# Four graph layers with residual norms on one core: the left operand of the scores in two column pieces, in the banks of the turned probabilities

## The chip, the cores and the metric

One NeuronCore of a Trainium2 chip runs the kernel. The metric is the device time of one execution in microseconds (us), as the median of several runs. Four compute engines work side by side, each in the order of its own instruction list: PE (TensorE, matmuls; its weight loads are shown as PEld), DVE (VectorE), ACT (ScalarE) and POOL (GpSimd). SP (SyncE) issues DMAs. An instruction waits on semaphores that other engines raise. SBUF is the working memory of 128 partitions, PSUM the memory in which matmuls accumulate, 8 banks of 512 fp32 columns.

## The reference

`x` is (16, 512, 64), `adj` is (512, 512). Each of four graph layers is followed by a residual sum and a layer norm:

```python
x = _layernorm(x + _L0_gnn_ref(x, 0, L0_gnn_net_params, adj), axis=-1)
x = _layernorm(x + _L1_gnn_ref(x, adj, L1_gnn_Wh, L1_gnn_bh, L1_gnn_W_out, L1_gnn_b_out), axis=-1)
x = _layernorm(x + _L2_gnn_ref(x, adj, adj, L2_gnn_weight, L2_gnn_bias), axis=-1)
x = _layernorm(x + _L3_gnn_ref(x, adj, L3_gnn_weight_self, L3_gnn_weight_neighbor, L3_gnn_bias), axis=-1)
```

The change lies in L1, an attention over the graph with 8 heads of width 128, whose heads are joined and go through the same layer once more with `W_out`:

```python
def gat_layer(x, graph, W, b):
    h = x @ W
    s = jnp.einsum('bnd,bmd->bnm', h, h) * graph
    s = jnp.where(s == 0.0, NEG_INF, s)
    a = jax.nn.softmax(s, axis=2)
    return jnp.einsum('bnm,bmd->bnd', a, h) + b
```

## The kernel before

**Stages.** L0 with the layer norm of the first 8 graphs (to about 87 us of the profile), the attention heads (to about 915), the attention's output layer (to about 1030), then L2 and L3.

**A unit.** In the head stage a unit `u` is one pair of heads of one graph: 8 graph pairs (`it`) x 8 units = 64. The output layer has 8 units more, each a pair of graphs. A unit has 4 blocks `l` of 128 rows of scores; each block gives a [128, 512] matrix for each of the two members `e` of the pair. The scores h h^T are written as x (W W^T) x^T: `left` makes (W W^T) x^T for both heads, and `scores` multiplies it with x^T. Products are done in fp16 with a high and a low part of each operand, so a product is three matmuls ("ways").

**The steps of a unit, in the order of the data** (line numbers of the profile):
- `left` (PE, L1201 to L1203): three matmuls of 512 columns, weights `GH`, `GL` (64 partitions), into bank 4 (`bU`). In the output layer `sum_h2` (L1211, L1212) takes its place.
- `left_high` (ACT, L633) and `left_low` (DVE, L918) read the bank into `YH` and `YL`.
- `scores` (PE): the mask (L1234, four matmuls) and the product (L1244, six), in pairs that use the upper and the lower 64 rows of PE's array.
- `scale_max` (DVE, L945): scores times the graph, with the row maxima; `negate` (POOL, L480); `exps` (ACT, L640); `recip` (DVE, L956); `norm` (POOL, L486, two operations).
- Two of the four blocks go on as fp32: `turn` (PE, L1261, 16 transposes) writes them into banks 2 and 3, `probs_low` (ACT, L657) and `probs_high` (DVE, L964) copy them out. The other two go as fp16 high and low parts (`high_0` L649, `low_0` L925, `halves_2` L496 and L499) through transposing DMAs (`send`, L324).
- `times_values` (PE, L1279 and L1288): probabilities times x, into bank 4. `u_high` (ACT, L662) and `u_low` (DVE, L969) read it.
- `head_out` (PE, L1300), `cat_small` (ACT, L669), `cat` (DVE, L976), `add_h2` (PE, L1310), and once a graph `keep_high` (ACT, L676) and `keep_low` (DVE, L983).
- At the start of a graph POOL prepares x: `double` (L466, L468) and `values` (L474).
- In the output layer `rows` (PE, L1319, L1320) makes the values, also in bank 4; `rows_sb` (ACT, L682, L683) and `rows_low` (DVE, L932) read them; `take_u` (ACT, L688), `rows_out` (PE, L1328), `take_out` (DVE, L988), `leaky` (DVE, L997), `add_x` (POOL, L505).

**The order.** The table `LAG` gives each step a number. The program of the stage is a list of slots, one for each block: the step `name` of block or unit index i stands in slot i (or 4 i) + int(LAG[name]), and the fraction sorts the steps of one slot. Each engine gets the steps that are its own, in that order; it does not wait for a slot of another engine, only for semaphores. The norm of graphs 8 to 15 (`later_*`: sum, square, variance, root, inverse; L784 to L794, L574, L822, L578, L832 to L842) is put in between for units 1 to 4, that of the first half after L1 (`early_*`) between units 4 and 5 of the output layer and the steps behind them. A square root on ACT (L578) takes a table load ahead of it and one behind it for the next exponential.

**Bank 4** is used in turn by `left`, `times_values` and `rows`. So `left` waits for `u_low` of an earlier unit, and `times_values` and `rows` wait for `left_low` of a later one.

## Time and profile before

| | |
|---|---|
| median of 3 runs | 1169.26 us (1168.3 to 1172.66) |
| the profiled execution | 1165.15 us, of which the span from first to last instruction is 1163.4 |
| PE busy | 1019.5 us, 88% |
| PE weight loads busy | 562.6 us, 48% |
| DVE busy | 943.8 us, 81% |
| ACT busy | 824.9 us, 71% |
| POOL busy | 860.8 us, 74% |
| chain that ended last, by engine | PE 34%, DVE 22%, POOL 20%, issue 11%, ACT 11% |
| mean granted TensorE clock | 0.98 of 2.4 GHz |

How to read it: the profile is one execution. Busy shares add up all stages; what a stage is bound by shows in its waits, "waiter <- releaser", and in the order of time of all engines side by side. A matmul's duration in a row is the time from its start to its modelled end; matmuls overlap, so the cost of one in a row of several is the distance of their starts.

### The profile page before, as it was taken

The page shows a single profiled execution, that of the slowest core. Times are in us where ns is not written, and L with a number is a line of the kernel's source. Part 1 is how long each engine was busy: PE and PEld are TensorE (multiplying, and loading weights), DVE is VectorE, ACT ScalarE, POOL GpSimd, SP SyncE. Part 2 cuts the span into 40 slices and gives each one's busy share as a digit, 9 for nine tenths or more (in the row PEclk, how much of TensorE's full clock was granted, in tenths as well). Part 3 has the DMA queues.
Part 4 walks back from the last instruction along what each step waited for, and adds up shares of the span by engine and source line. Part 5 has one row for each costly group of instructions (what it writes and reads, how often), then busy time and mean ns, then how long its engine had stood idle before and what let it go on. Part 6 is the DMA issues. An engine that isn't in the chain of part 4 may idle for free.

```text
span 1163.4 us, 29101 instructions
## 1 busy us (share of the span) xinstructions
PE 1019.5 (88%) x10216; PEld 562.6 (48%) x10216; DVE 943.8 (81%) x2275; ACT 824.9 (71%) x1848; POOL 860.8 (74%) x1271
## 2 busy tenths in 40 slices
PE   6986888999999899899999999999899988579986
PEld 5542444445445444444444445454454555366544
DVE  3458988988889898898988989898899878767665
ACT  4346898888878787788887888788788777622322
POOL 3035878888888988889888888888888889921241
PEclk9998999999999999999999999999999999989998
DMA  6001344444443434434434434434434343200012
GB/s 149 1 10 44 76 78 87 96 88 95 89 92 83 101 87 92 97 83 93 100 83 101 92 83 95 95 82 96 101 75 101 83 74 74 64 10 1 1 28 46
DMA packets 343697, 88.02 MB, mean 76 GB/s; under 512 B 342016, under 2 KB 343040, under 8 KB 343552
## 3 DMA queue, kind: packets, MB, share of 16 engines
q1 hardware_dynamic: 343552, 86.16, 34.8%
q8 instruction: 82, 1.34, 0.5%
q14 instruction: 63, 0.52, 0.2%
HBM read 4.33 MB, written 2.10 MB: 6 GB/s over the span
## 4 chain that ended last, share of the span: by engine, by line
PE 34%; DVE 22%; POOL 20%; issue 11%; ACT 11%; SPq 1%; DVEq 0%; DMA 0%; ACTq 0%; POOLq 0%
POOL arena L486 11%; PE PS L1143 7%; ACT arena L640 7%; DVE arena L945 6%; DVE arena L976 5%; PE PS L1279 5%; PE PS L1244 4%; PE PS L1310 4%; POOL arena L499 4%; PE PS L1112 4%; PE PS L1261 3%; PE PS L1288 3%; PE PS L1234 3%; POOL negm L480 2%; POOL arena L496 2%
## 5 line engine op out<-in xcount | busy, mean ns | idle before, releaser
L640 ACT ACTIVATE arena<-arena,negm 128x512 f32<-128x512 f32 x576 | 409.2, 713 | 154.5 <-POOL negm L480 152.1
L486 POOL TENSOR_SCALAR arena<-arena,rinv 128x512 f32<-128x512 f32 x576 | 426.9, 741 | 82.8 <-DVE rinv L956 41.0
L945 DVE CUSTOM_DVE_ANT_0 arena<-PS,ADJX 128x512 f32<-128x512 f32 x576 | 372.2, 684 | 1.2 <-issue 0.6
L1244 PE MATMUL PS<-arena 64*128 64x512 f16 x1728 | 237.9, 381 | 0.0
L1234 PE MATMUL PS<-MASK,IM 64*128 64x512 bf16 x1152 | 175.1, 382 | 34.7 <-DVE mx L945 33.2
L499 POOL TENSOR_TENSOR arena<-arena 128x512 f16<-128x512 f32 x144 | 165.0, 1166 | 5.8
L1279 PE MATMUL PS<-arena 128*64 128x256 f32 x1152 | 141.9, 388 | 11.3 <-DVE arena L932 6.3
L1244 PEld LDWEIGHTS PS<-arena 64*128 64x128 f16 x1728 | 86.5, 95 | 103.5 <-issue 4.5
L480 POOL TENSOR_TENSOR negm<-zero,mx 128x2 f32<-128x2 f32 x288 | 98.4, 342 | 40.2 <-DVE mx L945 19.2
L1261 PEld LDWEIGHTS PS<-ident,arena 64*128 64x128 f32 x2304 | 84.3, 140 | 87.7 <-issue 87.7
L1261 PE MATMUL PS<-ident,arena 64*128 64x64 f32 x2304 | 103.4, 230 | 15.7 <-POOL arena L486 15.6
L1279 PEld LDWEIGHTS PS<-arena 128*64 128x64 f32 x1152 | 79.4, 138 | 71.8 <-issue 42.9
L640 ACT ACTIVATION_READ_ACCUMULATOR arena<-arena,negm 128x1 f32 x576 | 109.1, 189 | 0.0
L1288 PE MATMUL PS<-arena 128*64 128x256 f16 x1728 | 106.9, 273 | 0.0
L1143 PE MATMUL PS<-arena,ATh 128*128 128x512 f16 x320 | 96.4, 383 | 9.9 <-DVE arena L757 9.9
L964 DVE COPY arena<-PS 128x512 f32<-128x512 f32 x144 | 98.7, 685 | 6.4 <-PE PS L1261 6.0
L1288 PEld LDWEIGHTS PS<-arena 128*64 128x64 f16 x1728 | 96.1, 110 | 11.9 <-issue 0.4
L925 DVE TENSOR_TENSOR arena<-arena 128x1024 f16<-128x1024 f32 x72 | 96.6, 1342 | 0.8 <-ACT arena L649 0.8
L976 DVE SCALAR_TENSOR_TENSOR arena<-PS,bhP,arena 128x512 f32<-128x512 f32 x128 | 90.2, 746 | 3.0 <-ACT arena L669 1.1
L657 ACT ACTIVATE arena<-PS 128x512 f32<-128x512 f32 x144 | 84.2, 584 | 7.9 <-PE PS L1261 5.7
L1234 PEld LDWEIGHTS PS<-MASK,IM 64*128 64x128 bf16 x1152 | 45.7, 96 | 88.2 <-DVE mx L945 67.1
L956 DVE RECIPROCAL rinv<-rsum 128x2 f32<-128x2 f32 x288 | 46.7, 162 | 51.1 <-PE PS L1244 39.0
(136 smaller groups left out, 1467.7 us busy)
## 6 DMA issues: line engine op xcount, KB each, us to landing
arena<-arena SPq DMA_TRANSPOSE x320, 2.8
X<-in_x_dram SPq DMA_DIRECT2D x8, 256.0 KB, 4.9
out_dram<-X SPq DMA_DIRECT2D x8, 256.0 KB, 2.6
arena<-in_adj_dram SPq DMA_DIRECT2D x1, 1024.0 KB, 8.3
arena<-in_L_gnn_Wh_dram SPq DMA_DIRECT2D x2, 256.0 KB, 3.4
arena<-in_L_gnn_W_out_dram SPq DMA_DIRECT2D x1, 256.0 KB, 3.5
arena<-in_L_gnn_weight_dram SPq DMA_DIRECT2D x2, 80.0 KB, 3.0
arena<-in_L_gnn_net_params_dram SPq DMA_DIRECT2D x2, 32.0 KB, 2.4
```

The source lines that it names most:

```text
L480: pool.tensor_tensor(negm[:, r, :], zero[:, :], mx[:, r, :], ALU.subtract).then_inc(S["s_neg"], 1)
L486: last = pool.tensor_scalar(E[:, r, e, :], E[:, r, e, :], rinv[:, r, e:e + 1], P_SCALE, ALU.mult, ALU.mult)
L499: last = pool.tensor_tensor(P16[:, u % 2, 1, 1, e, :], E[:, r, e, :], P16[:, u % 2, 1, 0, e, :], ALU.subtract)
L640: last = act.activation(E[:, r, e, :], E[:, r, e, :], ACT.Exp, bias=negm[:, r, e:e + 1], accum_out=rsum[:, r, e:e + 1])
L945: dve.tensor_tensor_reduce(out=E[:, r, e, :], in0=scores_of(l)[e], in1=ADJX[:, l % NB, :], scale=1.0, scalar=-3.0e38, op0=ALU.mult, op1=AL ...
L976: dve.scalar_tensor_tensor(C32[:, u % 2, e, :], product_of(u)[e], bhP[:, h:h + 1], CS[:, e, :], ALU.add, ALU.max).then_inc(S["c_sb"], 1)
L1143: last = pe.matmul(of_bank(m), left[:, j, P * i:P * i + P], right[:, q, j, halfc(c)], start=(k == 0), stop=(k == 3 * NB - 1))
L1234: pe.matmul(bS[e], IM[r, F - F * h:F - F * h + P], MASK[r, i, h, :], start=(h == 0), stop=False, tile_position=(F * e, 0))
L1244: last = pe.matmul(bS[e], left_part[r, u % 2, block], right, start=False, stop=(way == 2), tile_position=(F * e, 0))
L1261: last = pe.transpose(turned(h)[:, j, e, :], E[rows, r, e, P * j:P * j + P], ident[rows, rows], tile_position=(F * h, 0))
L1279: pe.matmul(columns[HALF_ROWS[e], 1], v, PT[:, u % 2, e, j], start=(j == 0), stop=(j == NB - 1), tile_position=(0, F * e))
L1288: last = pe.matmul(columns[HALF_ROWS[e], 0], v, PT16[:, u % 2, part_p, e, j], start=(j == 0 and way == 0), stop=(j == NB - 1 and way == 2) ...
```

## The change

- `left` makes the 512 columns as two pieces of 256: piece 0 from the upper 64 partitions of weights and x into bank 2, piece 1 from the lower 64 into bank 3. Six matmuls in three pairs take the place of three. For this `GH` and `GL` are filled on all 128 partitions. `sum_h2` writes the two pieces as well, with eight matmuls of 256 columns for four of 512.
- `left_high` and `left_low` read the two half banks.
- Waits: `left` and `sum_h2` wait for the copies of the turn before them (`p_low`, `p_high`) instead of `u_lo`; `turn` waits in addition for `left_low` of the operands made before it; `times_values` and `rows` wait for `u_lo` of the unit before instead of `left_low`.
- All numbers of `LAG` are new.

```diff
-    "left": 1.85, "scores": 4.05, "turn": 8.0, "times_values": 12.35, "add_h2": 14.8,
-    "head_out": 13.3, "rows": 11.0,
-
-    "later_square": 1.4, "later_root": 12.45, "early_square": 17.35, "early_root": 18.45, "high_0": 8.25, "left_high": 2.45, "exps": 5.5, "probs_low": 7.8, "u_high": 12.55,
-    "cat_small": 13.65, "keep_high": 15.45, "rows_sb": 11.1,
-
-    "later_sum": 1.25, "later_var": 2.75, "later_inverse": 15.7, "early_sum": 15.5, "early_var": 18.2, "early_inverse": 18.45, "low_0": 9.4, "rows_low": 12.05, "left_low": 3.05, "recip": 7.05, "scale_max": 5.3, "probs_high": 8.9, "u_low": 13.5,
-    "cat": 14.55, "keep_low": 16.45, "take_out": 14.35, "leaky": 18.0,
-
-    "columns": 7.25, "send": 16.45,
-
-    "later_center": 17.7, "later_scale": 10.35, "early_center": 15.6, "early_scale": 19.2, "halves_2": 7.7, "double": 0.05, "values": 2.45, "negate": 5.55, "norm": 7.45, "add_x": 18.85,
+    "left": 1.6, "scores": 3.85, "turn": 7.55, "times_values": 11.9, "add_h2": 14.5,
+    "head_out": 13.5, "rows": 9.5,
+
+    "later_square": 3.75, "later_root": 12.15, "early_square": 14.65, "early_root": 15.6, "high_0": 8.2, "left_high": 2.25, "exps": 5.4, "probs_low": 7.9, "u_high": 12.8,
+    "cat_small": 13.9, "keep_high": 15.45, "rows_sb": 9.95,
+
+    "later_sum": 3.6, "later_var": 10.45, "later_inverse": 15.55, "early_sum": 14.4, "early_var": 16.5, "early_inverse": 17.5, "low_0": 9.35, "rows_low": 10.65, "left_low": 2.95, "recip": 6.95, "scale_max": 5.25, "probs_high": 8.9, "u_low": 13.8,
+    "cat": 14.6, "keep_low": 17.55, "take_out": 14.8, "leaky": 17.25,
+
+    "columns": 4.8, "send": 12.95,
+
+    "later_center": 13.75, "later_scale": 18.55, "early_center": 15.15, "early_scale": 18.75, "halves_2": 7.3, "double": 0.05, "values": 4.55, "negate": 5.25, "norm": 7.25, "add_x": 18.0,
...
+        halves_of_left = PS[:, 2:4, 0:N // 2]
+
+        def two_halves(ap):
+            return ap.rearrange("p (e m) -> p e m", e=2)
+
+        def turned_before(u):
+
+            return NB // 2 * u + math.ceil((LAG["left"] - LAG["turn"] - 1) / 2)
+
+        def lefts_before(l):
+
+            return math.ceil((l + LAG["turn"] - LAG["left"]) / NB)
...
-            return PS[0:F, 6 + q, :].rearrange("p (k t d c) -> p k t d c", k=2, t=2, d=2)[:, :, :, 0, :]
+            return PS[:, 6 + q, :].rearrange("p (k t d c) -> p k t d c", k=2, t=2, d=2)[:, :, :, 0, :]
...
-                act.activation(YH[:, u % 2, :], bU, ACT.Copy).then_inc(S["y_hi"], 1)
+                act.activation(two_halves(YH[:, u % 2, :]), halves_of_left, ACT.Copy).then_inc(S["y_hi"], 1)
...
-                dve.tensor_tensor(YL[:, u % 2, :], bU, YH[:, u % 2, :], ALU.subtract).then_inc(S["y_lo"], 1)
+                dve.tensor_tensor(two_halves(YL[:, u % 2, :]), halves_of_left, two_halves(YH[:, u % 2, :]), ALU.subtract)\
+                    .then_inc(S["y_lo"], 1)
...
-                wait(pe, "u_lo", at.ubase + u - AV_AHEAD)
+                wait(pe, "p_low", at.half + turned_before(u))
+                wait(pe, "p_high", at.half + turned_before(u))
                 if u % 4 == 0:
                     wait(pe, XT_LANDED[g], 32 * (at.it + u // 8 + 1))
-                pe.matmul(bU, GH[0:F, u % 4, :], XH[0:F, g, :], start=True, stop=False, tile_position=(0, 0))
-                pe.matmul(bU, GL[0:F, u % 4, :], XH[0:F, g, :], start=False, stop=False, tile_position=(0, 0))
-                pe.matmul(bU, GH[0:F, u % 4, :], XL[0:F, g, :], start=False, stop=True, tile_position=(0, 0))\
-                    .then_inc(S["y_ps"], 1)
+                for way in range(3):
+                    for e in (0, 1):
+                        r = HALF_ROWS[e]
+                        right = (XL if way == 2 else XH)[r, g, N // 2 * e:N // 2 * e + N // 2]
+                        last = pe.matmul(halves_of_left[:, e, :], (GL if way == 1 else GH)[r, u % 4, :], right,
+                                         start=(way == 0), stop=(way == 2), tile_position=(F * e, 0))
+                last.then_inc(S["y_ps"], 1)
...
+                wait(pe, "y_lo", capped(at.ubase + lefts_before(l), UNITS))
                 wait(pe, "p_low", k)
                 wait(pe, "p_high", k)
                 wait(pe, "s_norm", at.base + l + 1)
...
             def times_values(at, u):
-                wait(pe, "y_lo", capped(at.ubase + u + AV_AHEAD + 1, UNITS))
+                wait(pe, "u_lo", at.ubase + u)
...
             def rows(at, u):
-                wait(pe, "y_lo", capped(at.ubase + u + before("rows", "left") + 1, UNITS))
+                wait(pe, "u_lo", at.ubase + u)
```

## Rows read from the trace of the kernel before

**Rows 1.** stretches; columns: length, busy us (count) by engine, granted clock, DMA share, GB/s.

```profile
500.00:600.00 100.00, 92.48 (x1022) 48.12 (x1018) 88.30 (x221) 81.79 (x190) 88.72 (x128) 1.00 0.44 91
...
738.00:745.00 7.00, 6.00 (x41) 2.02 (x43) 5.76 (x15) 4.87 (x12) 6.20 (x10) 0.76 0.46 103
```

**Rows 2.** waits, 250 to 900 us; columns: waiter, releaser, us in all, times, longest.

```profile
PE PS L1234 <- DVE mx L945: 17.4, 51, 0.7
```

**Rows 3.** order of time, one steady unit; columns: start, us, engine, line, operation.

```profile
513.25 0.60 ACT L662 ACTIVATE arena<-PS 128x512 f16<-128x512 f32 x1 [0.49 <-PE PS L1288]
...
514.56 0.68 DVE L964 COPY arena<-PS 128x512 f32<-128x512 f32 x1
...
515.44 0.38 PE L1201 MATMUL PS<-arena,GH 64*128 64x512 f16 x1
...
515.87 0.38 PE L1203 MATMUL PS<-arena,GH 64*128 64x512 f16 x1
...
516.77 1.40 DVE L976 SCALAR_TENSOR_TENSOR arena<-PS,bhP,arena 128x512 f32<-128x512 f32 x2
...
516.91 0.60 PE L1234 MATMUL PS<-MASK,IM 64*128 64x512 bf16 x4 [0.67 <-DVE mx L945]
...
518.23 1.08 PE L1310 MATMUL PS<-arena,WO 128*64 128x512 f32 x4
...
518.38 0.67 DVE L918 TENSOR_TENSOR arena<-PS,arena 128x512 f16<-128x512 f32 x1
...
519.24 0.71 PE L1261 MATMUL PS<-ident,arena 64*128 64x64 f32 x16
...
519.79 0.59 PE L1234 MATMUL PS<-MASK,IM 64*128 64x512 bf16 x4
...
520.22 0.81 PE L1244 MATMUL PS<-arena 64*128 64x512 f16 x6
...
522.04 1.95 PE L1279 MATMUL PS<-arena 128*64 128x256 f32 x16
...
525.40 0.60 ACT L662 ACTIVATE arena<-PS 128x512 f16<-128x512 f32 x1
...
528.01 0.38 PE L1203 MATMUL PS<-arena,GH 64*128 64x512 f16 x1
```

**Rows 4.** the same view of PE, a graph's first unit and the two behind it.

```profile
738.67 0.39 PE L1300 MATMUL PS<-arena,WH 64*128 64x512 f16 x2 [1.57 <-DVE arena L969]
...
739.75 0.38 PE L1203 MATMUL PS<-arena,GH 64*128 64x512 f16 x1
...
740.46 0.85 PE L1234 MATMUL PS<-MASK,IM 64*128 64x512 bf16 x4 [0.33 <-DVE mx L945]
...
753.05 0.38 PE L1203 MATMUL PS<-arena,GH 64*128 64x512 f16 x1
...
765.00 0.38 PE L1203 MATMUL PS<-arena,GH 64*128 64x512 f16 x1
```

**Rows 5.** the same view, first round of units, DVE and PE.

```profile
128.28 0.67 DVE L784 TENSOR_TENSOR arena<-arena,X 128x512 f32<-128x512 f32 x1
...
141.50 0.20 DVE L832 RECIPROCAL arena<-arena 128x8 f32<-128x8 f32 x1
...
142.94 0.68 DVE L964 COPY arena<-PS 128x512 f32<-128x512 f32 x1
...
143.77 1.95 PE L1279 MATMUL PS<-arena 128*64 128x256 f32 x16 [0.27 <-DVE arena L964]
...
149.45 0.69 DVE L969 TENSOR_TENSOR arena<-PS,arena 128x512 f16<-128x512 f32 x1 [2.06 <-ACT arena L662]
```

**Rows 6.** the same view, last units of the output layer.

```profile
1017.90 1.46 POOL L486 TENSOR_SCALAR arena<-arena,rinv 128x512 f32<-128x512 f32 x2
...
1019.61 1.66 DVE L842 TENSOR_TENSOR X<-arena 128x512 f32<-128x512 f32 x1
...
1024.00 3.61 PE L1279 MATMUL PS<-arena 128*64 128x256 f32 x16 [2.31 <-DVE arena L932]
```

More of the change, by code:

```diff
@@ L1 @@
 import itertools
+import math
 from contextlib import ExitStack
@@ L598, in _ @@
                 act.wait_ge(S["g_ps"], q + 1)
-                act.activation(GH[0:F, 2 * q:2 * q + 2, :].rearrange("p k (t c) -> p k t c", t=2),
+                act.activation(GH[:, 2 * q:2 * q + 2, :].rearrange("p k (t c) -> p k t c", t=2),
                                both_heads(q), ACT.Copy, scale=S_SCALE).then_inc(S["g_hi"], 1)
@@ L892, in _ @@
                 dve.wait_ge(S["g_hi"], q + 1)
-                dve.scalar_tensor_tensor(GL[0:F, 2 * q:2 * q + 2, :].rearrange("p k (t c) -> p k t c", t=2),
+                dve.scalar_tensor_tensor(GL[:, 2 * q:2 * q + 2, :].rearrange("p k (t c) -> p k t c", t=2),
                                          both_heads(q), S_SCALE,
-                                         GH[0:F, 2 * q:2 * q + 2, :].rearrange("p k (t c) -> p k t c", t=2),
+                                         GH[:, 2 * q:2 * q + 2, :].rearrange("p k (t c) -> p k t c", t=2),
                                          ALU.mult, ALU.subtract).then_inc(S["g_lo"], 1)
@@ L1191, in _ @@
             pe.wait_ge(S["q_done"], 2 * PAIRS)
-            AV_AHEAD = before("times_values", "left")
-            assert before("rows", "left") == AV_AHEAD and LAG["rows"] < LAG["times_values"]
+            assert LAG["times_values"] - NB < LAG["rows"] < LAG["times_values"]
             def left(at, u):
                 g = u // 4 % 2
-                wait(pe, "u_lo", at.ubase + u - AV_AHEAD)
+                wait(pe, "p_low", at.half + turned_before(u))
+                wait(pe, "p_high", at.half + turned_before(u))
@@ L1206, in sum_h2 @@
+                last.then_inc(S["y_ps"], 1)
             def sum_h2(at, u):
-                wait(pe, "u_lo", at.ubase + u - AV_AHEAD)
+                wait(pe, "p_low", at.half + turned_before(u))
+                wait(pe, "p_high", at.half + turned_before(u))
                 wait(pe, "h2_sb", 2 * u + 2)
-                for e in (0, 1):
-                    unit = IE[:, F - F * e:F - F * e + P]
-                    pe.matmul(bU, unit, H2h[:, 2 * u + e, :], start=(e == 0), stop=False)
-                    last = pe.matmul(bU, unit, H2l[:, 2 * u + e, :], start=False, stop=(e == 1))
+                for half in (0, 1):
+                    m = slice(N // 2 * half, N // 2 * half + N // 2)
+                    for e in (0, 1):
+                        unit = IE[:, F - F * e:F - F * e + P]
+                        pe.matmul(halves_of_left[:, half, :], unit, H2h[:, 2 * u + e, m], start=(e == 0), stop=False)
+                        last = pe.matmul(halves_of_left[:, half, :], unit, H2l[:, 2 * u + e, m], start=False, stop=(e == 1))
```

## The prediction, made before the changed kernel was run

> **What bounds the kernel now.** I read the busy time by stretch first, then the waits of the steady part, then one pass of the loop in order of time, and last the places that differ from that pass: a fall of the clock, the first graphs, the last units. A unit is four blocks of scores, one pair of heads of one graph; there are 64, then 8 of the output layer, and the 72 take most of the span. An index [-8] below counts blocks from the first block of the unit whose left operand is being made.
>
> No engine is full. In a stretch of 100 us of the steady part PE is busy for 92.5, DVE for 88, ACT for 82 and POOL for 89 [rows 1]. So the bound is a loop that goes through several engines, and the question is which of them waits last at the place that the change touches. One pass [rows 3]: the values product ends, ACT takes it (`u_high`, 513.25), DVE its low part, DVE copies turned probabilities (`probs_high`, 514.56), does the pair of maxima (`scale_max`) and `cat` (516.77 for 1.40, to 518.17); PE starts `add_h2` at 518.23, the turn at 519.24, two blocks of scores, and the values product at 522.04, which ACT takes at 525.40. That closes the loop: 12.15 us from 513.25 to 525.40, about five of them on ACT and DVE, seven on PE.
>
> `left`, the edited step, lies outside it. The first and the third of its three matmuls start at 515.44 and 515.87, the third ends by the model at 516.25, and the next scores start at 516.91 behind an idle of 0.67 that DVE's maxima (L945) end [rows 3]. It isn't this pass alone: between 250 and 900 us, which holds 52 or 53 units, PE waited for those maxima ahead of the masks of the scores 51 times, 17.4 us in sum or 0.34 each [rows 2].
>
> **The change, part by part.**
> **1. The left operand in two pieces.** Removed: three matmuls of 512 columns on 64 rows of the array, the first and the third starting 0.43 us apart [rows 3], so 0.215 each and 0.645 us a unit. Added: six of 256 columns, in three pairs that use both row groups. The nearest row is the scores' masks: four matmuls of 512 columns in two such pairs start at 519.79, and the next group at 520.22 [rows 3], so a pair of 512 columns costs 0.215, what a lone one costs. A pair of 256 should cost half, 0.108, and three pairs 0.32 us. Bounds for PE's saving: 0.32 us a unit if the pairs overlap, nothing if they don't (six of 0.108 are 0.645 again). Over 64 units that is 20.6 us or nothing, of PE's time. What of it reaches the end: nothing. The order of PE's work in a steady unit is the same after as before (I sorted both tables of slots: values product, turn, scores, head product, left, scores, `add_h2`, turn, two scores), and so the 0.32 us only lengthens the idle of 0.34 ahead of the scores, which DVE ends. ACT's reading of the operand doesn't move either: at that point ACT is in `cat_small`, which stands ahead of it on ACT. Term: 0. If that cover were gone, the term would be minus 20.6. In the output layer eight matmuls of 256 columns take the place of four of 512, on the whole array: the same columns, term 0.
>
> **2. The waits that the new place brings.** The operand goes to banks 2 and 3, where the turned probabilities lie, and so two waits arise. First, `left` waits for both copies of the turn before it. `probs_high` starts at 514.56 and takes 0.68, to 515.24; `left` starts at 515.44 anyway [rows 3]. Cost 0, and behind it stands the idle of 0.34. Second, the turn waits for the low part of the left operand (L918). Queued behind this wait on PE are the turn's 16 transposes, the two scores and the values product, which are on the loop; DVE's maxima, `recip` and POOL's `norm` wait for these. L918 starts at 518.38 and takes 0.67, to 519.05; the turn starts at 519.24 [rows 3]. Over the 64 units the time from the end of L918 to the turn is 0.25 to 0.42 in nearly all; this pass, with 0.19, is one of the shortest. The cost of a released wait: from `cat`'s end to `add_h2` it is 0.06 us (518.17 to 518.23) [rows 3]. So 0.13 us are left here, more elsewhere. Term: 0. Bounds: nothing, and, if the turn's several waits take up the spare time and as much again, 0.1 us in each of 64 units, 6 us. The values product no longer waits for the low part but for bank 4's last reader, which ended about 8 us before; `rows` in the output layer likewise. Nothing to gain: neither wait was last.
>
> **3. Slots laid out anew.** I compared the order on each engine, before and after. PE's and SP's are the same in the steady part, SP's sends too: a send two slots or more earlier in the table still stands between the same neighbours. On ACT, DVE and POOL only steps done once a graph move. `keep_low` (L983) goes from behind a pair of maxima to a place just before `u_low`, where DVE waits for ACT in most units. Its unit took 12.14 us (515.87 to 528.01) [rows 3], a plain one 11.95 (753.05 to 765.00) [rows 4]; the gain is at most 0.19, in 16 graphs 3 us, and at least nothing. `keep_high` moves behind an exponential. I take minus 1. `values` (POOL) trades one gap for another, 0.
>
> The layer norm of the second half of the graphs, done in the first two rounds of units, moves more. Its sums now stand ahead of `probs_high`, so ahead of the values product; its variances ahead of `cat`, on the loop; in return the ramp is free of two variances and starts with the maxima. Nearest rows: an inverse of 1.44 us (141.50 to 142.94) at that place left PE waiting 0.27 for L964 ahead of the values product [rows 5], so about 1.2 us are free there. A sum (four DVE operations, three of them like L784's 0.67 and a small one, some 2.6 us with what lies between) [rows 5] costs 1.4 there, three times, and one that meets an inverse 2.8; against that, units with a square root and its two table loads lose 2 us already, with DVE idle for 2.06 [rows 5], and part falls into that. Four variances of 0.9 (one such operation and a small one) ahead of `cat` cost 3.6, the ramp gives back about 3, the old places of the sums about 4. Net plus 1, bounds minus 4 and plus 5.
>
> In the last units, the norm of the first half blocks DVE: L842 stands at 1019.61 (two parts), the last `probs_high` behind it, and the last values product starts at 1024.00 after 2.31 us of idle [rows 6]. The turn that it needs could start when `norm` ends, at 1019.36 (1017.90 and 1.46) [rows 6]. The new table does that norm earlier, which frees about 2.4 us; but it also sets one `add_x` (an operation on POOL of about the length of `norm`'s two) ahead of the last `norm`, on POOL, which works without a gap there. Net minus 1.2, bounds minus 6 and plus 3. `rows` moves ahead of the head product, so that its copies are ready earlier for the values product; POOL sets the pace there, term 0.
>
> **4. The clock.** At 740.46, in a pass where PE had idled 1.57 us ahead of the head product and 0.33 behind `left`, the masks take 0.85 in place of 0.60 and the following work runs slower [rows 4]; the granted clock of 738 to 745 is 0.76, so part of it went at 1.2 GHz and the rest at 2.4 [rows 1]. That unit took 13.30 us (739.75 to 753.05), the next 11.95 [rows 4]: 1.35 us lost. In the steady part two of 14 graph starts have such a fall. The change takes 0.32 us of work out of just this place. I take one fall more, plus 1.4; bounds nothing and all 12 others, 16.
>
> The Trainium skill (TensorE: Matmul & The Clock Gate, Part 1) says that the default clock is the slow one and activity is what releases it, which speaks against taking work from PE where it waits anyway. By that rule the term could be the upper bound; the rows bear it out for two graph starts in 14.
>
> **Sum.** 0 + 0 - 1 + 1 - 1.2 + 1.4 = +0.2 us. Against the profiled execution (1165.15 us, of which 1163.4 are its span and 1.75 lie around it) that gives 1165.4. The median of the runs, 1169.26, lies 4.1 above that execution, so I forecast 1169 for the median.
>
> **The rivals.**
> **A, PE was the bound after all** (or all its waits shift by its saving). For it: 92.5% busy, and the chain of work passes through PE. Against: 51 waits behind `left`, each ended by DVE. It would give 1169.3 - 20.6 = 1149. Chance 0.10.
> **B, the layout pays** at both ends and in the graphs' own steps: minus 4, minus 6 and minus 3 at their bounds are minus 13, half of it minus 6.5, so 1156 to 1163. For it: the 2.31 us of PE idle before the last values product [rows 6], which an earlier `rows_low` and an earlier norm may remove. Against: POOL has no gap there. Chance 0.15.
> **C, the clock falls oftener.** Place: each graph's first unit. It decides from five more falls (5 x 1.35 = 6.8 us, above 0.5%); all twelve give 1169.3 + 16 = 1185. For it: two falls at exactly this place. Against: twelve starts without one have the same two idles. Chance 0.16.
> **D, the turn waits for the low part** by 0.1 to 0.25 us a unit: 6 to 16 us, 1176 to 1185. Chance 0.10.
> **E, the pairs don't overlap.** Then PE gains nothing, and the time is the same as in the forecast, in which it is held.
> The forecast itself: 0.49.
>
> So: faster by over 0.5% (about what a measurement of this kernel can tell from no change) 0.25, from A and B; within 0.5% 0.49; slower 0.26, from C and D. The range takes in B's lower end and most of C and D: 1156 to 1184; A and the far end of C are left out. The likeliest case's own range is 1163 to 1175.
>
> **What would show it.** `left` as six matmuls in about 0.32 us of starts; the idle ahead of the next masks grown from 0.34 to about 0.65, still ended by L945; a plain unit still 11.95 us; the turn still about 1.01 us after `add_h2`, not released by L918; as many clock falls as before, or a few more; the first values products of the second round later by one or two us, the last one earlier. Plain units of 11.6 would prove A; units of 12.1 with the turn released by L918, D; more units of 13.3, C.

## The result, and the profile after

The changed kernel takes 1175.79 us (median of 9 runs, 1173.41 to 1180.53) where the kernel before takes 1168.18 beside it: 1.0059 times, 95% interval 1.0046 to 1.0073. The profiled execution took 1175.9 us (span 1174.1, clock 0.968), 10.7 us more span than the one before (1163.4, 0.980), which was a short one of its kernel.

The busy times (us, share of the span, instructions) from the profile's page:

```profile
PE 1010.0 (86%) x10440; PEld 573.0 (49%) x10440; DVE 948.9 (81%) x2275; ACT 829.7 (71%) x1850; POOL 860.5 (73%) x1271
```

PE is busy 9.5 us less than before (1019.5) and the kernel is slower. Stretches (length, busy us by engine, granted clock, DMA share, GB/s), the first as in [rows 1]; and PE's wait that answers to [rows 2], 250 to 900 us:

```profile
500.00:600.00 100.00, 89.86 (x1024) 48.10 (x1024) 87.61 (x219) 81.00 (x186) 88.72 (x127) 0.99 0.44 92
446.00:453.00 7.00, 6.30 (x50) 2.42 (x52) 5.66 (x15) 4.77 (x13) 5.37 (x8) 0.76 0.55 125
```

```profile
PE PS L1255 <- DVE mx L960: 32.8, 51, 1.0
```

In order of time, one steady unit, as in [rows 3] (the line numbers have moved: `left` is L1220, masks L1255, maxima L960, left_low L932, `add_h2` L1332, turn L1283, `cat` L991):

```profile
509.43 0.29 PE L1220 MATMUL PS<-arena,GH 64*128 64x256 f16 x2
509.53 0.29 PE L1220 MATMUL PS<-arena,GL 64*128 64x256 f16 x2
509.64 0.29 PE L1220 MATMUL PS<-arena,GH 64*128 64x256 f16 x2
510.57 0.61 PE L1255 MATMUL PS<-MASK,IM 64*128 64x512 bf16 x4 [0.64 <-DVE mx L960]
...
512.03 1.08 PE L1332 MATMUL PS<-arena,WO 128*64 128x512 f32 x4 [0.21 <-DVE arena L991]
512.04 0.67 DVE L932 TENSOR_TENSOR arena<-PS,arena 128x512 f16<-128x512 f32 x1
513.21 0.71 PE L1283 MATMUL PS<-ident,arena 64*128 64x64 f32 x16
...
521.55 0.29 PE L1220 MATMUL PS<-arena,GH 64*128 64x256 f16 x2
```

The pairs start 0.11 us apart, the three take 0.32. This unit, the second of its graph, takes 12.12 us (to 521.55) where a plain one takes 11.95. PE's wait for the maxima has grown from 17.4 to 32.8 us over the same 51 times, from 0.34 to 0.64 each: the 0.3 us that `left` saves is idle time now. The turn starts 1.18 us after `add_h2`, in most units 1.01; L932, which it now waits for, ends 0.50 us before it, so the new wait isn't what delays it here (the experiment on `values` shows what does). So far all is as the prediction's first two parts have it.

Where the time goes shows when one sets the 72 starts of left_low side by side (number of the unit, from 0; us from mark to mark). What is called a unit's length below runs from the left_low before it to its own:

| stretch | before | after | difference |
|---|---|---|---|
| to unit 0 | 88.70 | 89.78 | +1.1 |
| units 0 to 3 | 35.57 | 33.15 | -2.4 |
| units 3 to 7 (later norm) | 57.35 | 64.12 | +6.8 |
| units 7 to 63 (steady) | 696.02 | 698.81 | +2.8 |
| units 63 to 71 (output layer) | 105.52 | 106.96 | +1.4 |
| from unit 71 to the end | 180.24 | 181.28 | +1.0 |

The first row is the loads': it ranges from 87.7 to 91.3 over the kernels below, whose first part is the same. The steady row holds falls of the clock, two before and three after (the masks of 1.04 us at 447.85, in the stretch at 0.76 above); what else is in it, the experiments tell. The later norm is the large one; with the stretch ahead of it, which has become shorter, units 0 to 7 take 4.4 us more. Order of time, ACT, DVE and PE in two of its units (L808 is the last operation of a sum, L588 the square, L592 the root, L979 `probs_high`, L676 `u_high`, L984 `u_low`, L1301 the values product):

```profile
127.32 0.69 DVE L808 TENSOR_TENSOR arena<-arena 128x512 f32<-128x512 f32 x1
127.93 0.68 DVE L979 COPY arena<-PS 128x512 f32<-128x512 f32 x1
128.11 0.63 ACT L588 ACTIVATE arena<-arena 128x512 f32<-128x512 f32 x1 [1.02 <-DVE arena L808]
128.76 1.28 ACT L592 ACT_TABLE_LOAD   x1
128.76 1.95 PE L1301 MATMUL PS<-arena 128*64 128x256 f32 x16 [1.89 <-DVE arena L979]
130.05 0.21 ACT L592 ACTIVATE arena<-arena 128x8 f32<-128x8 f32 x1
131.22 1.28 ACT L654 ACT_TABLE_LOAD   x1
133.94 0.58 ACT L676 ACTIVATE arena<-PS 128x512 f16<-128x512 f32 x1
134.55 0.69 DVE L984 TENSOR_TENSOR arena<-PS,arena 128x512 f16<-128x512 f32 x1 [2.02 <-ACT arena L676]
...
146.01 1.95 PE L1301 MATMUL PS<-arena 128*64 128x256 f32 x16 [1.99 <-DVE arena L979]
151.87 0.69 DVE L984 TENSOR_TENSOR arena<-PS,arena 128x512 f16<-128x512 f32 x1 [1.90 <-ACT arena L676]
```

The values product waits 1.89 and 1.99 us for `probs_high`, which stands behind the sum, and DVE still waits 2.02 and 1.90 for ACT's table loads, as in [rows 5] (2.06). The new wait has come on top of the old one.

### The profile page after: what moved, and what is told of

Read it like the earlier page. It is cut to its first block, busy times and chain, and to the rows that moved or that the text cites. A ratio compares the mean times of both kernels' runs of the same rounds, so it can differ in the third digit from the quotient of the medians.

```text
span 1174.1 us, 29598 instructions
## 1 busy us (share of the span) xinstructions
PE 1010.0 (86%) x10440; PEld 573.0 (49%) x10440; DVE 948.9 (81%) x2275; ACT 829.7 (71%) x1850; POOL 860.5 (73%) x1271
## 3 DMA queue, kind: packets, MB, share of 16 engines
q8 instruction: 84, 1.38, 0.5%
## 4 chain that ended last, share of the span: by engine, by line
PE 41%; DVE 26%; POOL 14%; issue 10%; ACT 7%; DVEq 1%; DMA 0%; SPq 0%; ACTq 0%; POOLq 0%
DVE arena L960 9%; POOL arena L500 7%; PE PS L1158 7%; PE PS L1265 6%; DVE arena L991 6%; PE PS L1301 6%; PE PS L1332 5%; PE PS L1127 4%; PE PS L1255 4%; PE PS L1283 4%; PE PS L1310 4%; ACT arena L654 3%; DVE arena L979 2%; POOL arena L513 2%; ACT arena L676 2%
## 5 line engine op out<-in xcount | busy, mean ns | idle before, releaser
L500 POOL TENSOR_SCALAR arena<-arena,rinv 128x512 f32<-128x512 f32 x576 | 433.2, 752 | 94.7 <-DVE rinv L971 52.5
L960 DVE CUSTOM_DVE_ANT_0 arena<-PS,ADJX 128x512 f32<-128x512 f32 x576 | 372.4, 684 | 2.4 <-PE PS L1265 1.4
L1265 PE MATMUL PS<-arena 64*128 64x512 f16 x1728 | 242.0, 385 | 0.0
L1255 PE MATMUL PS<-MASK,IM 64*128 64x512 bf16 x1152 | 178.1, 386 | 44.9 <-DVE mx L960 42.2
L1301 PE MATMUL PS<-arena 128*64 128x256 f32 x1152 | 142.3, 390 | 5.9 <-DVE arena L979 5.8
L1265 PEld LDWEIGHTS PS<-arena 64*128 64x128 f16 x1728 | 89.8, 96 | 103.1 <-issue 8.0
L1283 PEld LDWEIGHTS PS<-ident,arena 64*128 64x128 f32 x2304 | 84.1, 139 | 102.5 <-issue 102.5
L1283 PE MATMUL PS<-ident,arena 64*128 64x64 f32 x2304 | 103.2, 230 | 28.1 <-POOL arena L500 18.8
L494 POOL TENSOR_TENSOR negm<-zero,mx 128x2 f32<-128x2 f32 x288 | 89.6, 311 | 38.1 <-DVE mx L960 15.9
L1301 PEld LDWEIGHTS PS<-arena 128*64 128x64 f32 x1152 | 78.3, 138 | 67.9 <-issue 38.2
L979 DVE COPY arena<-PS 128x512 f32<-128x512 f32 x144 | 98.6, 685 | 10.2 <-PE PS L1283 9.0
L940 DVE TENSOR_TENSOR arena<-arena 128x1024 f16<-128x1024 f32 x72 | 100.1, 1390 | 2.6 <-ACT arena L663 2.2
L991 DVE SCALAR_TENSOR_TENSOR arena<-PS,bhP,arena 128x512 f32<-128x512 f32 x128 | 90.2, 746 | 2.7 <-ACT arena L683 0.6
L984 DVE TENSOR_TENSOR arena<-PS,arena 128x512 f16<-128x512 f32 x64 | 44.1, 690 | 54.2 <-ACT arena L676 54.2
L1255 PEld LDWEIGHTS PS<-MASK,IM 64*128 64x128 bf16 x1152 | 47.7, 97 | 81.6 <-DVE mx L960 59.4
```

Of the source, the lines that this page charges most:

```text
L500: last = pool.tensor_scalar(E[:, r, e, :], E[:, r, e, :], rinv[:, r, e:e + 1], P_SCALE, ALU.mult, ALU.mult)
L960: dve.tensor_tensor_reduce(out=E[:, r, e, :], in0=scores_of(l)[e], in1=ADJX[:, l % NB, :], scale=1.0, scalar=-3.0e38, op0=ALU.mult, op1=AL ...
L979: dve.tensor_copy(probs(u, i, 1), turned(1)).then_inc(S["p_high"], 1)
L991: dve.scalar_tensor_tensor(C32[:, u % 2, e, :], product_of(u)[e], bhP[:, h:h + 1], CS[:, e, :], ALU.add, ALU.max).then_inc(S["c_sb"], 1)
L1255: pe.matmul(bS[e], IM[r, F - F * h:F - F * h + P], MASK[r, i, h, :], start=(h == 0), stop=False, tile_position=(F * e, 0))
L1265: last = pe.matmul(bS[e], left_part[r, u % 2, block], right, start=False, stop=(way == 2), tile_position=(F * e, 0))
```

## The experiments

Theory at the start: the new operand is free and the new table of slots costs (S). Rival: the operand's pieces, their waits or a clock that falls oftener cost (L). All ratios are to the kernel before, run beside each; one thousandth is 1.17 us. "Base" is the changed kernel's code with the old table of slots.

**e1_old_slots: the base.**
```diff
-    "left": 1.6, "scores": 3.85, "turn": 7.55, ...      (the new LAG)
+    "left": 1.85, "scores": 4.05, "turn": 8.0, ...      (the whole LAG of before)
```


> The changed kernel's two-piece left operand with its new waits, in the old table of slots. Theory S (the slots cost, the left operand nothing): the time of the kernel before, 1168, within 2 us; the early norm's units 4 to 7 take what they took before, PE's busy time is lower by some 10 us. Rival L (the pieces, their waits or the clock that falls oftener for them cost): 1172 to 1176, and more of the steady units take 13.3 us or more.


Measured: 1.0001 (0.9984 to 1.0017). The operand in two pieces, with its waits, costs and gives nothing, within 2 us. In the profile the clock fell at the start of units 16, 28, 32 and 52.

**e2_layout_alone: the other half.**
```diff
 (kernel before)
-LAG = old
+LAG = new, but for rows, rows_sb, rows_low
```


> The kernel before, its left operand in bank 4 as it was, with the new table of slots (but for the output layer's rows, rows_sb and rows_low, which stay at their old places). Theory S: 1174 to 1177, nearly all of the loss. Rival L: 1168 to 1170.


Measured: 1.0221 (1.0206 to 1.0236), far more than the change as a whole and than either theory said. Units 0 to 7 are as in the changed kernel (96.4 us against 97.3), but units 69 to 71 take 17.19, 17.17 and 20.15 us in place of 13.84. I take it that the rows at their old slots don't fit the rest of that layer; no run shows it. The run puts a loss on the layout; its size can't be used.

**e3_later_back: the later norm alone put back.**
```diff
-"later_square": 3.75, "later_root": 12.15, "later_sum": 3.6, "later_var": 10.45, ...
+"later_square": 1.4, "later_root": 12.45, "later_sum": 1.25, "later_var": 2.75, ...
```


> The changed kernel with only the seven steps of the layer norm of the second half of the graphs at their old slots. If the norm's new place in the first two rounds of units is the main cost (6.8 us over units 4 to 7 by comparing the two traces): 1169 to 1170.5. If the loss is made in the steady part and the tail instead, and the delay of the first units is won back later: 1174 to 1176.


Measured: 1.0136 (1.0123 to 1.0149), worse than both, with units 0 to 3 at 41.2 us. Inside a slot the fractions order the steps, and the table has moved by up to 0.5 under the old numbers: with `scale_max` at 5.25, a sum at 1.25 stands behind the maxima and no longer ahead. Putting back a number doesn't put back an order. From here on each moved step keeps its neighbours, not its number.

**Which steps of the table: one group at a time on the base.**
```diff
 e5_only_later:  +"later_sum": 3.6, "later_var": 10.45, "later_inverse": 15.55, "later_square": 3.75, "later_root": 12.15, ...
 e6_only_output: +"early_sum": 14.45, "early_var": 16.5, "early_root": 15.6, ..., "rows": 9.25, "rows_sb": 9.95, "rows_low": 10.65,
                  "add_x": 18.0, "take_out": 14.8, "leaky": 17.25
 e8_only_keep:   +"keep_low": 17.45, "keep_high": 15.55
```


> The two-piece left operand in the old table of slots, with only the seven steps of the later layer norm (first two rounds of units) moved to where the changed kernel has them among their neighbours. Theory N (this norm's place is the main cost, 6.6 us over units 4 to 7 by the traces): 5 to 7 us slower than the kernel before, 1171 to 1173 on a chip that runs that one in 1166; units 4 and 5 take 16.7 and 17.3 us. Rival M (it is the norm together with the new slots of scores, turn and values product, as the loss of 13 us with the norm at its old slots in the new table suggests): under 3 us slower.

> The same base, with only the early layer norm, the rows, their copies and low part, add_x, take_out and leaky at the new places. By the traces of both kernels: units 66 to 68 take 1.6 us less and unit 71 and the tail some 4 us more, so 1 to 3 us slower. If the prediction's term for the last units holds instead: 1 us faster.

> The same base, with only keep_low and keep_high at the new places. The changed kernel's first unit of a graph took 13.24 us in place of 13.64 in about half of the graphs. If that is these two steps' doing: 3 to 6 us faster than the kernel before. If it only gives back what the moved `values` took a unit or two earlier: the same, within 2 us.


Measured: 1.0034 (1.0021 to 1.0047), 1.0029 (1.0017 to 1.0042) and 0.9955 (0.9941 to 0.9969): +4.0, +3.4 and -5.3 us. The first falls short of theory N's 5 us by 1 and clears the bound of 3 that M had set; the second lies half a microsecond beyond its range, with the sign that the traces gave and not the prediction's; the third is the first of its two cases.

**e16_before_keep: the same on the kernel before.**
```diff
 (kernel before)
-"keep_high": 15.45, ... "keep_low": 16.45
+"keep_high": 15.55, ... "keep_low": 17.45
```


> The kernel before, left operand and all, with only keep_low and keep_high at the new places. If the gain of e8_only_keep (0.9955) is these two steps' alone: 0.9955 within 0.0015, first units of a graph at 13.2 us. If it needs the shorter left operand: 0.998 or more.


Measured: 0.9950 (0.9933 to 0.9968). The gain needs nothing of the new operand. Where it comes from shows in DVE and POOL, in order of time, first the base, then e8 (L998 is `keep_low`, L971 the reciprocal, L500 `norm`):

```profile
323.76 0.69 DVE L998 SCALAR_TENSOR_TENSOR arena<-PS,arena 128x512 f16<-128x512 f32 x1
324.54 0.17 DVE L971 RECIPROCAL rinv<-rsum 128x2 f32<-128x2 f32 x1
324.80 1.46 POOL L500 TENSOR_SCALAR arena<-arena,rinv 128x512 f32<-128x512 f32 x2 [0.43 <-DVE rinv L971]
```

```profile
324.66 0.17 DVE L971 RECIPROCAL rinv<-rsum 128x2 f32<-128x2 f32 x1 [0.20 <-issue]
325.07 1.46 POOL L500 TENSOR_SCALAR arena<-arena,rinv 128x512 f32<-128x512 f32 x2
327.53 0.68 DVE L998 SCALAR_TENSOR_TENSOR arena<-PS,arena 128x512 f16<-128x512 f32 x1
```

At its old place `keep_low` delays a reciprocal of 0.17 us, and POOL, which hardly has a gap from there to the next graph's start, waits 0.43 for that. At the new place it delays `u_low` and PE by 0.68, but at the graph's start POOL is still behind and swallows that: in the plain graphs the unit there takes 13.22 in place of 13.68 us and the one before it 12.17 in place of 12.06, 0.35 us less for a graph. POOL's waits for the reciprocal, 250 to 900 us, base and e8:

```profile
POOL arena L500 <- DVE rinv L971: 25.3, 55, 1.5
```

```profile
POOL arena L500 <- DVE rinv L971: 16.4, 41, 0.9
```

**e10_values_back.**
```diff
 (changed kernel)
-"values": 4.55
+"values": 2.25
```


> The changed kernel with only POOL's `values` back at its old place, ahead of the halves. With `values` at the new place the second unit of each graph takes 12.13 in place of 11.95 us and the first one wavers between 13.24 and 13.67. Theory V (`values` costs what keep_low gives): 12.13 becomes 11.95, all first units take 13.23, and the kernel is 4 to 6 us faster than the changed one, 1.002 of the kernel before. Rival: the first units keep their 13.67, at most 3 us faster, 1.005 or more.


Measured: 1.0033 (1.0021 to 1.0045), 3.0 us faster than the changed kernel's 1.0059 and 4.7 than its second run (1.0073, below). Between the theories in time; in the trace V holds: the second unit of a graph is back at 11.95 and ten of the eleven first units from 20 to 60 take 12.5 to 13.4 us (the other holds a fall of the clock). Changed kernel, then e10, POOL (L488 is `values`):

```profile
503.28 1.47 POOL L500 TENSOR_SCALAR arena<-arena,rinv 128x512 f32<-128x512 f32 x2 [0.58 <-DVE rinv L971]
504.96 0.40 POOL L488 COPY arena<-X 128x256 f32<-128x256 f32 x1
505.46 2.33 POOL L500 TENSOR_SCALAR arena<-arena,rinv 128x512 f32<-128x512 f32 x2
...
511.49 1.46 POOL L500 TENSOR_SCALAR arena<-arena,rinv 128x512 f32<-128x512 f32 x2
```

```profile
498.87 0.40 POOL L488 COPY arena<-X 128x256 f32<-128x256 f32 x1
501.35 1.46 POOL L500 TENSOR_SCALAR arena<-arena,rinv 128x512 f32<-128x512 f32 x2 [0.24 <-DVE rinv L971]
```

At the old place the 0.40 us come out of a wait for the reciprocal (0.24 are left of 0.58), at the new one POOL carries them on to a `norm` that ends at 512.95, and the turn starts at 513.21, 0.26 us behind it, about the least distance between the two in these traces; in e10 that turn is back at 1.01 us after `add_h2`. Over the 13 graphs of units 11 to 63, with 1.35 us taken off for each fall of the clock, the changed kernel takes 644.4 us, e10 641.0, e8 641.0, the base 644.8, the kernel before 643.2. `values` takes 3.4 of this stretch; `keep_low` gives 3.8 against the base and 2.2 against the kernel before.

**The later norm: DVE's order or ACT's?**
```diff
 (on e5)
 e11: +"later_sum": 3.95, "later_var": 10.65          (behind probs_high and cat)
 e14: +"later_square": 4.7, "later_root": 12.45       (ACT's order as before)
```


> As e5_only_later, but the later norm's sums stand just behind `probs_high` and its variances just behind `cat`, where e5 has them just ahead. If the loss of 4 us is DVE's order (the values product waits for `probs_high` behind a sum, add_h2 for `cat` behind a variance): at most 1 us slower than the kernel before, units 4 and 5 at 14 to 15.5 us. If the loss comes through ACT's squares, roots and table loads or POOL's share instead: still 3 to 5 us slower, units 4 and 5 at 16.7 and 17.2.

> As e5_only_later, but on ScalarE the later norm's squares stand behind the copy of the values product and its roots ahead of the exponential as in the old table, DVE's sums, variances and inverses as in e5. In e5 and in the changed kernel ACT waits 1.0 and 1.5 us with a square for DVE's sum, with the square root's table load and the way back behind it, and u_low still waits 2 us for ACT. If ACT's order is the cause: at most 1 us slower than the kernel before, units 4 and 5 at 14 to 15.5 us. If DVE's sums and variances ahead of probs_high and cat cost by themselves: still 3 us or more slower.


Measured: 1.0067 (1.0055 to 1.0079) and 1.0026 (1.0012 to 1.0041). e11 is slower than both of its theories said. e14 is 3.0 us slower than the kernel before, the lower end of its second theory, in which DVE's order costs by itself. PE's waits of 124 to 180 us (waiter, releaser, us, times, longest) in the base, the changed kernel, e11 and e14:

```profile
PE PS L1322 <- DVE arena L984: 7.1, 4, 1.9
...
PE PS L1301 <- DVE arena L979: 0.6, 2, 0.3
```

```profile
PE PS L1322 <- DVE arena L984: 5.0, 3, 1.7
PE PS L1301 <- DVE arena L979: 3.9, 2, 2.0
...
PE PS L1332 <- DVE arena L991: 1.3, 2, 1.1
```

```profile
PE PS L1322 <- DVE arena L984: 9.0, 3, 3.8
...
PE PS L1301 <- DVE arena L979: 0.8, 2, 0.4
```

```profile
PE PS L1301 <- DVE arena L979: 4.3, 2, 2.4
PE PS L1332 <- DVE arena L991: 4.1, 4, 1.2
PE PS L1322 <- DVE arena L984: 3.7, 3, 1.5
```

In the base PE waits for hardly anything but `u_low`, the wait that ACT's table loads make. Behind `probs_high` (e11) the sum no longer holds up the values product, but ACT's square waits for it with two table loads behind, and `u_low` comes up to 3.8 us late. With ACT's order put right (e14) the waits for `probs_high` and `cat` stay. Units 4 and 5 take 15.71 and 16.25 us in place of e5's 16.77 and 17.14, but e5's profile has a fall of the clock in each (0.76 from 136 to 143 and from 147 to 154 us) and e14's has none there, and the times, 1.0034 and 1.0026, lie within each other's intervals. So the cost is DVE's order, 3.0 of the 4.0 us; that ACT's order has a part in e5 isn't shown. In the base no term of this appears because the sums stand (128.05 to 130.4 us) in the time in which DVE would wait for ACT's table loads anyway: `u_low` waits 0.30 us in the unit with a sum and 2.23 in the one without, and PE's wait for it is 1.91 in the one and 1.72 in the other. That place cost next to nothing, and leaving it gives nothing back.

The Trainium skill (ScalarE: Activation LUTs, What ACT_TABLE_LOAD costs) gives 1.28 us for the load and 1.38 for a drain, 2.66 in all. The trace has the load at 1.28 and no drain: the square ends at 128.74, the load runs from 128.76 to 130.04, the root starts at 130.05. Here a switch costs 1.3 us, and the measurement decides. By the page's figure two switches a unit would cost 5.3 us, an estimate, by the trace's 2.6.

**The output layer in its parts.**
```diff
 e13_only_early (on the base): +the seven early_* steps of e6, nothing else
 e15_root_old   (on e6):       +"early_root": 18.45, "early_inverse": 18.48, "early_scale": 19.2
 e12_keep_rows  (on e8):       +"rows": 9.25, "rows_sb": 9.95, "rows_low": 10.65
```


> The two-piece left operand in the old table, with only the six steps of the early layer norm at the new places. If this norm is the whole cost in the output layer (its root and table load now stand ahead of ACT's copy of a values product): 4 to 5 us slower than the kernel before, 1.004. If it is the rows: the same within 1.5 us. By the prediction's term: 1 us faster.

> As e6_only_output (1.0029 of the kernel before), but the early norm's root, inverse and scale stay at their old places; centre, sums, squares and variances, the rows and the rest are at the new ones. If the second pair of table loads ahead of ACT's copy of a values product is what costs: 3 to 5 us faster than e6, 0.999. If the sums are (the turn waited 4.7 us for left_low, which stood behind them): within 1.5 us of e6.

> As e8_only_keep (0.9955 of the kernel before) with the output layer's rows, their copy and low part at the new places as well, and nothing else of that layer. If these make units 66 to 68 shorter (by 1.6 us in sum) and the early norm alone makes unit 71 long: 1 to 2 us faster than e8, 0.994. If the rows, which now wait for ACT's copy of the values product before them (idle 5.03 us ahead of the last ones), are what costs: 2 to 4 us slower than e8, 0.998.


Measured: 1.0066 (1.0054 to 1.0078), 0.9992 (0.9979 to 1.0005), 0.9950 (0.9938 to 0.9962). The early norm at its new place costs 7.7 us by itself, more than any case that I had written down, and 3.4 with the rest of the output layer moved as well (e6); with its root, inverse and scale left where they were (e15), the cost is gone, 4.3 us. The rows alone give 0.6 us over e8, within the interval, though unit 68 takes 12.42 in place of 14.10. The changed kernel, last units (L519 `add_x`, L802 an early sum, L702 ACT's copy of the values product, L1341 `rows`):

```profile
988.87 1.27 POOL L519 TENSOR_TENSOR arena<-arena,X 128x512 f32<-128x512 f32 x1
990.17 1.28 DVE L802 TENSOR_REDUCE arena<-arena 128x8 f32<-128x512 f32 x2 [2.27 <-POOL arena L519]
992.82 0.67 DVE L932 TENSOR_TENSOR arena<-PS,arena 128x512 f16<-128x512 f32 x1
993.64 0.88 PE L1283 MATMUL PS<-ident,arena 64*128 64x64 f32 x16 [3.76 <-DVE arena L932]
...
1018.39 1.28 ACT L592 ACT_TABLE_LOAD   x1
1020.95 1.28 ACT L654 ACT_TABLE_LOAD   x1
1023.67 0.57 ACT L702 ACTIVATE arena<-PS 128x512 f32<-128x512 f32 x1
1024.30 0.23 PE L1341 MATMUL PS<-IE,arena 128*128 128x64 f16 x1 [4.93 <-ACT arena L702]
```

Two things: the sum, early in DVE's queue, waits 2.27 us for `add_x` with left_low behind it, and the turn, which since the change waits for left_low, idles 3.76 us; and the root brings two table loads ahead of ACT's copy, for which PE waits 4.93. In e15 the first stays (3.81 us) and the second goes, one of the two loads with it. So the cost goes with the second, and the runs don't put a price on the first:

```profile
1012.68 0.60 ACT L702 ACTIVATE arena<-PS 128x512 f32<-128x512 f32 x1 [0.26 <-PE PS L1310]
1015.17 1.28 ACT L592 ACT_TABLE_LOAD   x1
```

**The clock.**
```diff
 after_again:                    the changed kernel, no edit
 e7_left_x2 (changed kernel), e19_best_left_x2 (on e18, below), left:
-                for way in range(3):
+                for way in (0, 1, 2) * 2:
```


> The changed kernel as it is, on the chip of these experiments, for a comparison of the same chip and for a second look at where the clock falls in the steady units. 0.6% slower than the kernel before, 1172 to 1174 where that one takes 1166. If the falls belong to places in the program, units 28, 40 and 44 are long again; if they wander, others are.

> The changed kernel with the three pairs of matmuls of the left operand done twice in all 64 units (the second time starts the sum anew, so the result is the same). It puts back 0.32 us of work into the idle ahead of the next scores. If the clock falls oftener for the work that is gone: 1 to 4 us faster than the changed kernel, 1172 to 1175, with fewer units of 13.3 us or more in the steady part. If the idle time just takes it: the same, 1176 within 1.5. If PE is the bound after all: 20 us slower, 1196.

> e18_best with the three pairs of the left operand's matmuls done twice, 0.32 us more work for PE in each of 64 units (result unchanged). If less work for PE makes its clock fall oftener at the graphs' starts: 1 to 3 us faster than e18 and no fall in the profile. If the falls don't hang on it: the same within 1 us.


Measured: 1.0073 (1.0050 to 1.0095), 1.0057 (1.0044 to 1.0071) and 0.9943 (0.9924 to 0.9962), the last beside 0.9945 for e18. With 20 us more of matmuls PE is no bound, and the time is the same. The profile of the changed kernel's second run has falls at units 20, 24, 28 and 40, the first had 28, 40 and 44; both profiles with the doubled `left` have none in the steady units. That is weak evidence for the prediction's mechanism, as the profiles of e8 and e15 have none either, with `left` done once. The times show nothing of it: e19 is 0.2 us from e18 by the ratios (0.7 by the medians), and e18's profile has two. A gain of 1 us is not excluded, one of 3 is hard to fit into e19.

That the clock as a whole costs nothing is not shown. Between executions of one kernel the time goes with the granted clock: of the changed kernel's nine, the fastest (1173.41 us) had 0.974 and the slowest (1180.53) 0.964; of thirty of the kernel before, the fastest (1164.08) had 0.980 and the slowest (1173.03) 0.971. The changed kernel's six runs beside the others had 0.968 on average, the kernel before's fourteen 0.976. A longer wait of PE may bring a fall with it, and each price measured here contains such falls; how much of the 6.9 us they are stays open.

**Together.**
```diff
 e17 (changed kernel): later_*, early_*, values back, placed by their neighbours:
   +"later_sum": 1.1, "later_square": 1.3, "later_root": 12.3, "early_center": 15.28, "early_root": 18.35, "values": 2.25, ...
 e18 (on e15): +"keep_low": 17.45, "keep_high": 15.55
```


> The changed kernel with the three suspects (later norm, early norm, `values`) at the places among their neighbours that they had before; the left operand, the new slots of everything else, keep_low, keep_high and the rows stay. If these three are the whole loss and the shift of all other slots is neutral: as fast as e12_keep_rows, 0.995 of the kernel before. If the other slots cost something by themselves: 0.998 to 1.002.

> What the experiments found to pay, put together: the two-piece left operand, keep_low and keep_high at the new places (0.9955 alone), the output layer's slots of e15_root_old (0.9992 alone), later norm and `values` at their old ones. If the terms add: 0.9947 of the kernel before, 1162. If keep's gain and the output layer's cover each other: 0.9965 or more.


Measured: 0.9972 (0.9956 to 0.9988) and 0.9945 (0.9925 to 0.9965). Without the three suspects the changed kernel is 10 us faster than it was and 3 faster than the kernel before, between the two cases of the expectation; some 2 us to e12's 0.995 are left, in its profile in units 0 to 3 (36.48 us) and the output layer, and I didn't trace them further. In e18 the terms add: 6.4 us faster than the kernel before.

## Why the prediction missed

It said no change, 1169; it is 0.6% slower. The time lies in its range, which was wide; the layout's sum, taken as -1.2 us, was wrong in sign and measured +5 to +7. That the miss isn't larger is luck: `keep_low`, of which 1 us was expected, gave back 5.3 of the 10 to 12 that the other moved steps cost. By its own steps:

| step | taken (bounds) | measured |
|---|---|---|
| 1 left in two pieces | 0 (-20.6 to 0) | 0.1, e1 (interval -1.9 to +2.0) |
| 2 waits | 0 (0 to +6) | 0.1 together with step 1 (e1); with the new slots three idles of PE ahead of turns in the output layer (0.6, 1.0, 3.8 us), price not told apart |
| 3 keep_low, keep_high | -1 (-3 to 0) | -5.3 (e8), -5.8 (e16) |
| 3 values | 0 (no bounds) | +3.0 to +4.7 (changed kernel less e10) |
| 3 later norm | +1 (-4 to +5) | +4.0 (e5) |
| 3 last units, early norm and rows | -1.2 (-6 to +3) | +3.4 (e6) |
| 4 clock | +1.4 (0 to +16) | not told apart: 1.35 by the profiles' count of falls in the steady units (three for two), part of it inside the terms above |

The measured parts sum to +5.2 to +6.9 us; the whole is +6.9 (1.0059) and +8.5 (1.0073). Each part has an interval of some 1.5 us to either side, so the agreement is no proof that none is missing.

**Right:** the first step whole, down to the wait that takes up the 0.32 us; rival A fell (a doubled `left` costs nothing), and rival D fell in the graphs. Rival B fell too: the layout costs. Of C, the profile's steady units have one fall more and not five; what the clock took in all is open.

**Wrong, "`values` (POOL) trades one gap for another, 0".** This stood without a row. POOL has 89 us of work in 100 [rows 1] and its gaps are waits for the reciprocal; one place lies inside such a wait, the other delays the `norm` that the turn needs. That is some 0.25 us once a graph, 16 times.

**Wrong in size, `keep_low`.** I bounded the gain by its own unit's length over a plain one, 0.19 us. But the 0.43 us that POOL loses are paid where POOL is behind, in the next graph's first unit, 13.65 us against 11.95 without any fall of the clock, and for this step I had not looked there. Of the 5.3 us the 13 steady graphs account for 3.8 against the base; the rest lies in the other graphs or in falls of the clock (the base's profile has four, e8's none) and isn't told apart.

**Wrong, the later norm's "old places of the sums about 4" given back, and "part falls into that".** A sum moved out of DVE's wait for ACT's table loads gives nothing back, and in its new place it doesn't fall into that wait but adds to it: in the changed kernel PE waits 1.89 and 1.99 us for `probs_high` and 1.65 and 1.72 for `u_low` in the same units. I had costed DVE's queue and not ACT's: the square waits for the sum, with both table loads behind it, which is why placing the sum behind `probs_high` (e11) made it worse, 7.8 us.

**Wrong in sign, the last units.** I counted when the norm's inverse would be out of DVE's way and forgot that its root takes ACT through two table loads ahead of a copy on the loop: 4.9 us of idle on PE, and 4.3 us of time once root, inverse and scale are put back (e15). That step 2's new wait isn't free where a sum blocks DVE's queue ahead of left_low (3.8 us of idle) I had missed too, as steps 2 and 3 were costed apart; but e15 has this idle and is as fast as the kernel before, so a cost of it is not shown.

**The clock.** I took one fall more, and my upper bound was all 12 other starts. Of the 13 graph starts of units 11 to 63 three and four fell in the changed kernel, two in the kernel before, and four in the base that is as fast as that one. The Trainium skill (TensorE: Matmul & The Clock Gate, Part 1) says that the default state is the slow one and that activity releases it; of work taken from PE the traces bear this out at most in part, as the base with 0.32 us less in each unit kept its clock at nine of 13 starts.

## What to carry to other kernels

Ask of every small step moved in an in-order queue not only whether its engine has a gap, but which short operation behind it another engine is waiting for: an operation of 0.7 us ahead of a reciprocal of 0.17 cost 5 us, where the whole rewrite of the operand changed 0.1. A place inside a wait that exists anyway was free, and leaving it earned nothing; and a new wait must be costed again for every place where its producer can be late, after the other moves and not before. When a table of slots orders work by fractions, undo a move by its neighbours, not by its number.

## What the runs showed of the hardware that I had not expected

The clock's falls wander. The same kernel fell at units 28, 40 and 44 in one execution and at 20, 24, 28 and 40 in another; each costs 1.35 to 1.5 us (a first unit of some 14.5 us in place of 13.65 and the next at 12.5 in place of 11.87), and the two executions took 1175.9 and 1179.2 us. Part of the difference lies in the output layer, where the granted clock from 920 to 1000 us was 0.98 in the first and 0.94 in the second and units 63 to 71 took 106.96 and 109.23 us. A comparison of two traces unit by unit shows such falls as if they belonged to the edit; they have to be counted out first, as in the sums over units 11 to 63 above.
